# An eight-layer transformer on one core: the second wide layer's value products made during the third mixture, kept in device memory and loaded per half batch

## The chip, the cores and the metric

The kernel runs on one core of one Trainium2 chip. The metric is the device time of one execution in microseconds (us). The engines are TensorE (PE, whose weight loads have rows of their own, PEld), VectorE (DVE), ScalarE (ACT), GpSimd (POOL) and SyncE (SP, which here only issues transfers). An engine name with a q (SPq, ACTq, DVEq, PEldq) is that engine's instruction queue. TensorE's granted clock has two levels in the rows: 1.00 is 2.4 GHz, 0.50 is 1.2 GHz.

## The reference, cut to what matters

x is 8 batches of 256 tokens of width 128, ctx likewise. Four pairs of a cross attention and a feed-forward layer follow each other, each added to x. The change touches the third feed-forward layer (a mixture with one expert per token) and the attention after it:

```python
# third feed-forward layer: every token goes to its best of 8 experts
logits = (x @ w_red) @ wg_n.T
idx = argmax(softmax(logits)); h = gelu(x @ W1[idx] + b1[idx]); o = (h @ W2[idx] + b2[idx]) * max(softmax(logits))
x = x + o
# fourth attention: 16 heads of 64, queries from x, keys and values from ctx
q, k, v = _layernorm(x) @ Wq, ctx @ Wk, ctx @ Wv
x = x + softmax(q @ k.T / 8 + mask) @ v @ Wo
```

The values v = ctx @ Wv depend on the inputs alone, so they can be made at any time after ctx and Wv are on the chip.

## The kernel before, in words

All engines have one program each, written out by hand; semaphores order them. 2048 tokens are 16 tiles of 128 tokens, 8 batches of two tiles. The layers are `raw`, `ffn0`, `rows`, `ffn1`, `bias`, `ffn2`, `keys`, `ffn3`; `ffn2` and `keys` are the two of this case.

**The mixture (`ffn2`).** `tensor2` (PE), `scalar2` (ACT), `vector2` (DVE), `pool2` (POOL) and `routed_sync` (SP). DVE finds each token's expert and its place in a table of 23 slots of 128 tokens, each slot with one expert (`place_all`, L2447), and then the expert of each slot and its bias (`slot_tables`, L2466). POOL scatters the 16 tiles of normalised tokens to `routed_x` in device memory, one indirect transfer per tile (L2502). Meanwhile SP and ACT each load the first weights of every second slot (`first_weights`, L2300): the queue reads the slot's expert number into a register and issues a load of 128 KB. SP waits for all scatters (L2312), and loads the slots' rows `XS` in six transfers (L2315). PE fills its wait with 50 products that nobody reads (L2382), waits for the table (L2384), reads all 23 expert numbers into registers (L2385), waits for the weights and for the first rows, turns the rows (`turn_rows`, L2340), and goes through the slots (`up`, `down`). DVE reads the 23 numbers too (L2538), copies the turned rows and adds the second bias into `OS`, which SP stores to `routed_out` (L2321). POOL gathers the first four tiles back (L2505), and DVE adds the first two to x (`add_routed`, L2483); with these the next layer can begin. The other twelve tiles are gathered and added in the first batch of `keys` (L1246, L1317).

**The wide attention (`keys`).** 8 batches of four steps (u = 0 to 3); a step handles four heads, as two pairs. In a step PE's order (`step`, L1051) is: `scores` of this step's two pairs (L1011), `weighted` of the step two back (probabilities times values, L1046), the queries and keys of a coming pair (`queries_keys`, L977 and L978; call it QK a), the first transposes of the step one back (L1024), a quarter of the values (`values`, L990), the queries and keys of one more pair (QK b), the second transposes, and in step 1 the output product of the batch before (L998). DVE's order is: the maxima of both pairs (L1221), the copy of QK a out of bank 7 (L1191), in step 0 the statistics of the next batch's normalisation (`norm_stats`, L1355), a copy of turned probabilities (L1234), the copy of the values out of bank 6 (L1198), and another copy (L1234). ACT does the exponentials, the copy of QK b (L1108) and half of the turned copies (L1127); POOL scales the probabilities (L1315). Bank 7 holds one QK at a time, so QK b waits for DVE's copy of QK a; bank 4 holds one turned half at a time, so the second transposes wait for DVE's copy of the first (`w_pt`, L1020). Bank 6 is shared by values, `weighted` and `norm`. The values make 32 quarters in the layer, each a product of 128 by 128 with 512 columns in two passes, and each followed by one DVE copy.

Of the kernel before, what the change touches and what calls it, by code (L numbers as in the profile page):

```python
# [25 lines left out]
P = 128  # L26
# [64 lines left out]
def build(nc, w, out, layers):  # L91

    with ExitStack() as ctx:
# [109 lines left out]
        w_av, w_ot = sem("w_av"), sem("w_ot")  # L203
        w_qk, w_qk_out, w_v, w_v_out = sem("w_qk"), sem("w_qk_out"), sem("w_v"), sem("w_v_out")
# [59 lines left out]
        S["W1ALL"] = W1ALL  # L264
# [5 lines left out]


        @block.sync
        def _(sp):
# [17 lines left out]
            for A in layers_attn:  # L291
# [7 lines left out]
                if A.kind == "bias":  # L299

                    sp.wait_ge(stage_done, A.stages - 1)
                    sp.dma_start(ctx_all, ctxT_v).then_inc(ctx_all_in, 16)
                    ffn.clear_routed(sp)
                    if len(plan) > layer_of["ffn2"]:
                        ffn.routed_sync(sp)
                    continue
                with sp.Fori(0, BATCH - 1) as b:
                    sp.wait_ge(ctx_ready, A.ctx + b + 1)
                    sp.dma_start(ctxT_in[:], ctxT_v[:, bass.ts(b + 1, SEQ)]).then_inc(ctx_in, 16)
                    if A.kind == "raw":  # L310
# [634 lines left out]
        def wide_tensor(pe, A, following):  # L945
# [14 lines left out]
            def norm(b):  # L960
                pe.wait_ge(xn_ready, A.xn + TPB * b + TPB)
                if not known_below(b, 1):
                    pe.wait_ge(w_v_out, A.values + 4 * b)
# [64 lines left out]
            def weighted(b, u):  # L1028
# [4 lines left out]
                if u == 0:  # L1033
# [3 lines left out]
                if not (isinstance(b, int) and b == BATCH - 1):  # L1037
                    if u == 1:
                        pe.wait_ge(w_ln_out, A.batches + b + 2)
                    elif u >= 2:  # L1040
# [10 lines left out]
            def step(part, b, u):  # L1051
# [13 lines left out]
                if u < 3:  # L1065
# [21 lines left out]
            values(0, 0, None)  # L1087
# [78 lines left out]
        def wide_vector(dve, A, following):  # L1166
# [70 lines left out]
            def step(part, b, u):  # L1237
# [23 lines left out]
                if u < 3:  # L1261
# [34 lines left out]
            values(0, 0)  # L1296
# [171 lines left out]
def feed_forward(nc, ctx, sb, sem, S, w):  # L1468
# [46 lines left out]
    routed_x, routed_out, W1ALL = S["routed_x"], S["routed_out"], S["W1ALL"]  # L1515
    zrow = sb("zrow", [P, D])
    places, place_f, first_best = sb("places", [P, TILES], U32), sb("place_f", [P, TILES]), sb("first_best", [P, TILES])
    slot_expert = sb("slot_expert", [P, SLOTS], U32)
    XS = W1ALL[:, 0:SLOTS * P].rearrange("p (s d) -> p s d", s=SLOTS)
# [7 lines left out]
    OS = both[:, 0:SLOTS * P].rearrange("p (s d) -> p s d", s=SLOTS)  # L1527
# [51 lines left out]
    w1_in = sem("w1_in")  # L1579
    rows_turned, rowsT_ready = sem("rows_turned"), sem("rowsT_ready")  # L1580
# [707 lines left out]
    WAITING = 50  # L2288
# [16 lines left out]
    def routed_sync(sp):  # L2305


        sp.wait_ge(r_table, 2)

        for s in range(0, SLOTS, 2):  # L2310
            first_weights(sp, s)
# [38 lines left out]
    def tensor2(pe, A):  # L2350
# [30 lines left out]

        for _ in range(WAITING):  # L2382
            pe.matmul(bank[0][:], identB[:], onesB[:].unsqueeze(1).broadcast_to([P, 4, P]), start=True, stop=True)
# [12 lines left out]

    def scalar2(act, A):
# [5 lines left out]
        act.wait_ge(r_table, 2)  # L2403
        for s in range(1, SLOTS, 2):
            first_weights(act, s)
# [102 lines left out]
    def vector2(dve, A, before_last):  # L2508
# [17 lines left out]
        place_all(dve, link)  # L2526
        slot_tables(dve, link)
        dve.wait_ge(r_gate, 1)
# [252 lines left out]
```

## Time and profile before

| | |
|---|---|
| runs of before | 1469.32 us median of 3 (1468.84 to 1473.71) |
| the profiled execution | 1468.57 us, span 1466.8 us from first to last instruction, 30541 instructions |
| busy share of the span | PE 89%, PEld 63%, DVE 67%, ACT 59%, POOL 48% |
| mean granted clock | 0.966 |
| moved by DMA | 30.61 MB, mean 21 GB/s over the span |

The profiled execution lies 0.75 us under the median of the runs, and its span is 1.8 us shorter than its time. All places below are given in us from the span's start. The mixture's fill-in products begin at 954.7, its row transposes at 982.9, and the last slot ends near 1009; `keys` runs from there to about 1346.

### The profile page before, as it was taken

Reading aid. Unit: us, or ns where it says so; the run is one execution under the profiler, and the core shown is the slowest. Engines: PE = TensorE matmul, PEld = TensorE weight load, DVE = VectorE, ACT = ScalarE, POOL = GpSimd, SP = SyncE. Lnnn points to the kernel's source line nnn. Section 1 sums busy time; section 2 is a strip of 40 time slices with the busy share of each in tenths; the row PEclk is TensorE's granted clock in tenths of the full one; section 3 lists DMA queues with packets and bytes.
Section 4 is the critical chain, followed back from the end, with each engine's and each line's share of the span. In section 5 each row is a group of like instructions: output and inputs, shape, how many; then the busy total and the mean of one; then the engine's idle time right before and its main releaser. Section 6 shows DMA issues by size and latency. Waiting matters only on the chain.

```text
span 1466.8 us, 30541 instructions
## 1 busy us (share of the span) xinstructions
PE 1304.3 (89%) x9638; PEld 930.1 (63%) x9638; DVE 986.1 (67%) x3505; ACT 872.7 (59%) x1860; POOL 711.0 (48%) x968
## 2 busy tenths in 40 slices
PE   5998899999999778888887888859799999998998
PEld 2554457777777567777774455537577777776665
DVE  6567377667766689988985555523666667665566
ACT  3666556666666577877864666513566666664421
POOL 5442045555454399999983333041654444543300
PEclk9999999999999989999999999979899999999999
DMA  2007000000000200000000000052000000000000
GB/s 74 16 19 273 10 8 5 1 2 4 4 4 4 85 1 1 1 1 0 1 1 1 1 2 1 2 153 82 21 7 4 4 4 4 4 0 1 1 15 15
DMA packets 25758, 30.61 MB, mean 21 GB/s; under 512 B 4144, under 2 KB 21824, under 8 KB 25152
## 3 DMA queue, kind: packets, MB, share of 16 engines
q1 hardware_dynamic: 23056, 25.87, 5.5%
q0 software_dynamic: 1024, 2.10, 0.5%
q10 hardware_dynamic: 1584, 1.44, 0.4%
q8 instruction: 52, 0.85, 0.3%
q14 instruction: 42, 0.34, 0.1%
HBM read 24.29 MB, written 5.11 MB: 20 GB/s over the span
## 4 chain that ended last, share of the span: by engine, by line
PE 66%; DVE 13%; ACT 8%; issue 7%; POOL 4%; DMA 1%; DVEq 0%; ACTq 0%; SPq 0%; POOLq 0%
PE bank L1011 8%; PE bank L1046 8%; PE bank L1024 6%; PE bank L998 4%; PE bank L977 4%; DVE sb_both L2065 4%; PE bank L978 3%; PE bank L990 3%; PE bank L435 3%; PE bank L492 2%; ACT sb_KM L652 2%; ACT bank L1959 2%; PE bank L2582 2%; PE bank L2098 2%; PE bank L2099 2%
## 5 line engine op out<-in xcount | busy, mean ns | idle before, releaser
L1315 POOL TENSOR_TENSOR sb_both<-sb_both,sb_winv 128x512 f32<-128x512 f32 x256 | 261.0, 1041 | 321.6 <-DVE sb_winv L1227 321.6
L1117 ACT ACTIVATE sb_both<-sb_both,sb_wneg 128x256 f32<-128x256 f32 x512 | 253.0, 495 | 128.2 <-DVE sb_wneg L1221 128.2
L1991 POOL TENSOR_TENSOR sb_KM<-sb_OT 128x1024 f32<-128x1024 f32 x128 | 240.1, 1912 | 17.6 <-DVE sb_QT L2031 7.2
L1221 DVE CUSTOM_DVE_ANT_0 sb_both<-bank,sb_pen 128x256 f32<-128x256 f32 x512 | 182.1, 420 | 0.0
L1879 PE MATMUL bank<-sb_ident,sb_both 128*128 128x128 f32 x1024 | 137.8, 286 | 45.9 <-DVE sb_both L2065 23.6
L2065 DVE SCALAR_TENSOR_TENSOR sb_both<-sb_KM,sb_best,bank 128x1024 f32<-128x1024 f32 x128 | 158.6, 1273 | 14.4 <-ACT bank L1959 13.7
L1959 ACT ACTIVATE bank<-sb_KM 128x1024 f32<-128x1024 f32 x128 | 130.1, 1024 | 48.0 <-DVE sb_both L2065 32.7
L1879 PEld LDWEIGHTS bank<-sb_ident,sb_both 128*128 128x128 f32 x1024 | 119.4, 147 | 59.5 <-DVE sb_both L2065 33.0
L1024 PE MATMUL bank<-sb_ident,sb_both 128*128 128x128 f32 x1024 | 134.9, 275 | 16.8 <-DVE sb_QT L1234 14.4
L1024 PEld LDWEIGHTS bank<-sb_ident,sb_both 128*128 128x128 f32 x1024 | 118.8, 142 | 36.0 <-issue 22.3
L1011 PE MATMUL bank<-sb_KM 64*128 64x256 f32 x1024 | 130.1, 394 | 0.0
L1046 PE MATMUL bank<-sb_QT,sb_VP 128*64 128x256 f32 x1024 | 124.6, 385 | 3.2 <-DVE sb_QT L1234 1.6
L1234 DVE COPY sb_QT<-bank 128x512 f32<-128x512 f32 x128 | 87.9, 687 | 35.5 <-PE bank L1024 34.2
L1011 PEld LDWEIGHTS bank<-sb_KM 64*128 64x128 f32 x1024 | 95.1, 190 | 20.2 <-issue 8.1
L1046 PEld LDWEIGHTS bank<-sb_QT,sb_VP 128*64 128x64 f32 x1024 | 68.6, 136 | 51.0 <-issue 21.9
L1127 ACT ACTIVATE sb_QT<-bank 128x512 f32<-128x512 f32 x128 | 75.2, 587 | 38.5 <-PE bank L1024 38.5
L1117 ACT ACTIVATION_READ_ACCUMULATOR sb_both<-sb_both,sb_wneg 128x1 f32 x512 | 95.9, 187 | 0.0
L1108 ACT ACTIVATE sb_KM<-bank 128x512 f32<-128x512 f32 x64 | 38.3, 598 | 68.4 <-PE bank L978 68.3
L637 ACT ACTIVATE sb_xnT_all<-bank 128x1024 f32<-128x1024 f32 x48 | 49.0, 1022 | 49.4 <-PE bank L441 49.4
L764 DVE TENSOR_REDUCE sb_VP<-bank 128x4 f32<-128x1024 f32 (+1 forms) x48 | 58.7, 1223 | 29.0 <-PE bank L441 28.8
L1191 DVE COPY sb_KM<-bank 128x512 f32<-128x512 f32 x64 | 44.1, 689 | 41.5 <-PE bank L978 41.5
L435 PE MATMUL bank<-sb_QT,sb_outT 32*128 32x512 f32 x384 | 54.2, 634 | 12.4 <-DVE sb_VP L764 5.3
(319 smaller groups left out, 2543.8 us busy)
## 6 DMA issues: line engine op xcount, KB each, us to landing
sb_ctxT_in<-in_ctxT SPq DMA_DIRECT2D x24, 128.0 KB
routed_x<-sb_zrow SPq DMA_DIRECT2D x1, 1472.0 KB, 10.0
sb_W1ALL<-routed_x SPq DMA_DIRECT2D x5, 256.0 KB, 4.8
routed_out<-sb_both SPq DMA_DIRECT2D x5, 256.0 KB, 2.3
sb_XO<-in_ctx SPq DMA_DIRECT2D x8, 128.0 KB, 2.0
sb_WKQ<-in_WKQ SPq DMA_DIRECT2D x1, 1024.0 KB, 8.9
sb_F<-in_F SPq DMA_DIRECT2D x1, 1024.0 KB
sb_W1ALL<-in_ctxT SPq DMA_DIRECT2D x1, 1024.0 KB, 6.0
```

Of the source, the lines that this page charges most:

```text
L435: pe.matmul(bank[r][:], q[rows], keys, start=True, stop=False)
L1011: last = pe.matmul(s[:, h, i, :], QK[rows, t, 0, i * P:(i + 1) * P], QK[rows, t, 1, :], start=True, stop=True)
L1024: last = pe.transpose(bank[4 + i][:, n * P:(n + 1) * P], PRW[:, t % 4, h, i, kt * P:(kt + 1) * P], ident[:])
L1046: last = pe.matmul(bank[6][rows, (t % 2) * SEQ:(t % 2 + 1) * SEQ], VW[:, kt, (2 * t + h) * 64:(2 * t + h + 1) * 64], PTW[:, t % 2, h, kt, ...
L1117: last = act.activation(p, p, ACT.Exp, scale=-1.0, bias=wneg[:, t % 4, h, i:i + 1], accum_out=wsum[:, t % 4, h, i:i + 1])
L1221: dve.tensor_tensor_reduce(PRW[:, t % 4, h, i, :], s[:, h, i, :], mask, -1.0, BIG, ALU.add, ALU.min, wneg[:, t % 4, h, i:i + 1]).then_inc( ...
L1234: dve.tensor_copy(PTW[:, t % 2, :, :, 0:P], bank[4][:].rearrange("p (h i q) -> p h i q", h=2, i=TPB))\
L1315: pool.tensor_tensor(p, p, winv[:, t % 4, :, i:i + 1].broadcast_to([P, 2, SEQ]), ALU.mult).then_inc(w_norm, 1)
L1879: last = pe.matmul(weight_bank(c), gated[:, h % 4, c * P:(c + 1) * P], ident[:], is_transpose=True, start=(h == 0 and c % 4 == 0), stop=(h ...
L1959: act.activation(sig_bank(h), pairsum[:, h % 4, :], ACT.Sigmoid).then_inc(sig_ready, 1)
L1991: pool.tensor_tensor(dst, s[:, h, 0, :].unsqueeze(2).broadcast_to([P, NK, NK]), s[:, h, 1, :].unsqueeze(1).broadcast_to([P, NK, NK]), ALU. ...
L2065: dve.scalar_tensor_tensor(out=gated[:, h % 4, :], in0=pairsum[:, h % 4, :], scalar=best[:, t % 2, h, TOPK - 1:TOPK], in1=sig_bank(h), op0 ...
```

## The change

- In the mixture, PE's 50 fill-in products go. In their place PE makes all values of the next attention: 16 tiles of tokens, two halves of 512 columns each, into banks 2 to 5, two tiles ahead of the copies. ACT copies each low half and DVE each high half into one of four buffers `VS` (`values_out`); a buffer is used again when its store has landed. DVE copies the first half between `place_all` and `slot_tables`, the others after `slot_tables`. After its last product PE waits for all copies, then goes on at the wait for the table.
- SP stores each finished tile, 128 rows of 4 KB, to `keys_values` in device memory: 16 stores of 512 KB. SP and ACT issue the weight loads one by one from the fifth tile on, behind that tile's store or copy. SP waits for all 16 stores ahead of the scatters' wait.
- `XS` moves from `W1ALL` to `both`, the place of `OS`.
- In `keys` no values are made or copied: `values` goes from PE and DVE, 32 products and 32 copies. SP loads the values of a half batch (512 KB, rows of 2 KB) into `VW`: two loads ahead of the layer, behind the key mask's load, and two in each round of its loop, each after `weighted` has read what it overwrites. `weighted` waits for these loads, and `norm` for the copy of `weighted`, as bank 6 no longer holds values.

```diff
+        v_made, v_low, v_high = pre_done, pre_out, n_half
+        v_stored, V_STORED = [x_in, x_rest_in, rowmask_in, const_in], (16, 16, 16, 64)
...
+        def load_values(sp, b, half_):
+
+            cols = slice(half_ * GROUP, (half_ + 1) * GROUP)
+            sp.dma_start(VW[:, :, cols], keys_values[bass.ds(b * SEQ, SEQ), cols].rearrange("(k p) n -> p k n", p=P))\
+              .then_inc(v_in[half_], 16)
...
+                if A.kind == "keys":
+                    load_values(sp, 0, 0)
+                    load_values(sp, 0, 1)
                 with sp.Fori(0, BATCH - 1) as b:
                     sp.wait_ge(ctx_ready, A.ctx + b + 1)
                     sp.dma_start(ctxT_in[:], ctxT_v[:, bass.ts(b + 1, SEQ)]).then_inc(ctx_in, 16)
+                    if A.kind == "keys":
+                        sp.wait_ge(w_av, A.pairs + PAIRS * b + 4)
+                        load_values(sp, b + 1, 0)
+                        sp.wait_ge(w_av, A.pairs + PAIRS * b + PAIRS)
+                        load_values(sp, b + 1, 1)
...
-                pe.wait_ge(w_v_out, A.values + 4 * b)
+                    if A.kind == "keys":
+                        pe.wait_ge(w_ot, heads(b - 1, 1))
+                    else:
+                        pe.wait_ge(w_v_out, A.values + 4 * b)
...
-                if u == 0:
+                if A.kind == "keys":
+                    pe.wait_ge(v_in[u // 2], V_IN[u // 2] + 16 * (b + 1))
+                elif u == 0:
...
-                if u < 3:
+                if A.kind == "keys":
+                    pass
+                elif u < 3:
                     values(b, u + 1, heads_so_far)
...
-    XS = W1ALL[:, 0:SLOTS * P].rearrange("p (s d) -> p s d", s=SLOTS)
+    VS = [W1ALL[:, TOKENS:TOKENS + 1024], W1ALL[:, TOKENS + 1024:TOKENS + 2048],
+          xnT_all[:, 0:1024], xnT_all[:, 1024:2048]]
+    XS = both[:, 0:SLOTS * P].rearrange("p (s d) -> p s d", s=SLOTS)
+    OS = XS
...
     def routed_sync(sp):
-        sp.wait_ge(r_table, 2)
-        for s in range(0, SLOTS, 2):
-            first_weights(sp, s)
+        weights_left = list(range(0, SLOTS, 2))
+        for t in range(TILES):
+            sp.wait_ge(v_low, V_LOW + t + 1)
+            sp.wait_ge(v_high, V_HIGH + t + 1)
+            sp.dma_start(keys_values[t * P:(t + 1) * P, :], VS[t % 4]).then_inc(v_stored[t % 4], 16)
+            if t == 4:
+                sp.wait_ge(r_table, 2)
+            if t >= 4 and weights_left:
+                first_weights(sp, weights_left.pop(0))
+        for n in range(4):
+            sp.wait_ge(v_stored[n], V_STORED[n] + 16 * (TILES // 4))
         sp.wait_ge(r_scattered, 16 * TILES)
...
-        for _ in range(WAITING):
-            pe.matmul(bank[0][:], identB[:], onesB[:].unsqueeze(1).broadcast_to([P, 4, P]), start=True, stop=True)
+        for t in range(TILES):
+            for half_ in range(2):
+                if t >= 2:
+                    pe.wait_ge((v_low, v_high)[half_], (V_LOW, V_HIGH)[half_] + t - 1)
+                pe.matmul(bank[2 + 2 * (t % 2) + half_][:], ctx_all[:, t * P:(t + 1) * P],
+                          WV3[:, half_ * GROUP:(half_ + 1) * GROUP], start=True, stop=True).then_inc(v_made, 1)
+        pe.wait_ge(v_low, V_LOW + TILES)
+        pe.wait_ge(v_high, V_HIGH + TILES)
         pe.wait_ge(r_table, 2)
         experts = [pe.value_load(slot_expert[0:1, s:s + 1], min_val=0, max_val=EXPERTS - 1) for s in range(SLOTS)]
...
+    def values_out(eng, t, half_):
+
+        eng.wait_ge(v_made, V_MADE + 2 * t + half_ + 1)
+        if t >= 4:
+            eng.wait_ge(v_stored[t % 4], V_STORED[t % 4] + 16 * (t // 4))
+        to, src = VS[t % 4][:, half_ * GROUP:(half_ + 1) * GROUP], bank[2 + 2 * (t % 2) + half_][:]
+        if half_ == 0:
+            eng.activation(to, src, ACT.Copy).then_inc(v_low, 1)
+        else:
+            eng.tensor_copy(to, src).then_inc(v_high, 1)
...
-        act.wait_ge(r_table, 2)
-        for s in range(1, SLOTS, 2):
-            first_weights(act, s)
+        for t in range(TILES):
+            values_out(act, t, 0)
+            if t == 4:
+                act.wait_ge(r_table, 2)
+            if t >= 4 and 2 * t - 7 < SLOTS:
+                first_weights(act, 2 * t - 7)
...
         place_all(dve, link)
+        values_out(dve, 0, 1)
         slot_tables(dve, link)
+        for t in range(1, TILES):
+            values_out(dve, t, 1)
```

## Rows read from the trace of the kernel before

**Rows 1.** Busy time of each engine over the span, from the page.
```profile
PE 1304.3 (89%) x9638; PEld 930.1 (63%) x9638; DVE 986.1 (67%) x3505; ACT 872.7 (59%) x1860; POOL 711.0 (48%) x968
```
**Rows 2.** A stretch of `keys`: length, busy PE PEld DVE ACT POOL, clock, DMA share, GB/s.
```profile
1128.00:1162.00 34.00, 33.60 (x236) 24.52 (x235) 24.68 (x108) 23.60 (x78) 17.00 (x27) 1.00 0.01 4
```
**Rows 3.** The chain that ended last, in `keys`: start, length, what.
```profile
1037.75 0.98 POOL sb_W1ALL L2495
...
1084.97 0.88 PE bank L990 x2
...
1151.46 0.48 DVE sb_batch_stats L1359 x2
...
1152.97 0.70 DVE sb_QT L1234
...
1153.81 1.06 PE bank L1024 x8
...
1189.28 0.48 DVE sb_batch_stats L1359 x2
...
1323.37 0.86 PE bank L990 x2
```
**Rows 4.** The chain that ended last, at the end of the mixture's wait.
```profile
977.52 2.22 DMA routed_x<-sb_xn_all,sb_places
979.76 2.98 DMA sb_W1ALL<-routed_x
982.88 0.45 PE bank L2347
```
**Rows 5.** Instructions of the mixture in order of time: PE's fill-in, DVE's slot tables.
```profile
954.75 5.61 PE L2383 MATMUL bank<-sb_onesB,sb_identB 128*128 128x512 bf16 x20
...
957.34 0.32 DVE L2469 TENSOR_TENSOR sb_QT<-sb_QT 128x161 f32<-128x161 f32 x1
...
959.54 0.54 DVE L2480 TENSOR_REDUCE sb_QT<-sb_QT 128x46 f32<-128x368 f32 x1
```
**Rows 6.** PE's queue reads the expert numbers: ns min/median/max, first and last start.
```profile
L2385 PEldq TENSOR_LOAD <-sb_slot_expert x23: 298/308/570, 962.8 to 977.9; - x23
```
**Rows 7.** Instructions in order of time, `keys`: start, length, engine, line.
```profile
1032.23 0.70 PE L977 MATMUL bank<-sb_xnT,sb_WQ 128*128 128x256 f32 x2 [1.08 <-DVE sb_KM L1191]
...
1159.78 0.69 DVE L1191 COPY sb_KM<-bank 128x512 f32<-128x512 f32 x1 [0.54 <-PE bank L978]
...
1160.45 1.04 PE L990 MATMUL bank<-sb_WV,sb_ctxT 128*128 128x512 f32 x2
...
1161.32 0.59 PE L977 MATMUL bank<-sb_xnT,sb_WQ 128*128 128x256 f32 x2
```
**Rows 8.** DVE's copies of the values: ns min/median/max, first and last start.
```profile
L1198 DVE COPY sb_VP<-bank x64: 652/691/693, 192.0 to 1324.3; 128x512 f32<-128x512 f32 x64
```
**Rows 9.** The first stretch of the fill-in, columns as in rows 2.
```profile
954.00:958.00 4.00, 3.83 (x28) 1.84 (x29) 2.98 (x13) 1.79 (x3) 0.00 (x0) 0.62 0.00 0
```
**Rows 10.** DMA issues: weight loads and stores of rows, KB each, us to landing.
```profile
sb_VP<-in_F ACTq DMA_DIRECT2D x4, 128.0 KB
...
routed_out<-sb_both SPq DMA_DIRECT2D x5, 256.0 KB, 2.3
```
**Rows 11.** Three stretches with full DMA engines, columns as in rows 2.
```profile
140.00:145.00 5.00, 3.86 (x36) 2.07 (x40) 4.79 (x22) 2.29 (x2) 0.72 (x1) 1.00 1.03 409
966.00:970.00 4.00, 0.83 (x4) 0.20 (x2) 0.00 (x0) 0.00 (x0) 2.92 (x4) 1.00 0.96 305
506.00:510.00 4.00, 1.57 (x15) 1.38 (x13) 3.24 (x19) 1.54 (x3) 1.96 (x2) 0.99 1.15 363
```
**Rows 12.** The chain that ended last, behind the slots: the first gathers' landing.
```profile
1012.87 4.12 DMA sb_W1ALL<-routed_out,sb_places
```
**Rows 13.** Two stretches of `keys`' first batch, columns as in rows 2.
```profile
1036.00:1041.00 5.00, 3.21 (x16) 1.85 (x14) 3.50 (x21) 4.55 (x18) 4.24 (x5) 1.00 0.09 27
1043.00:1049.00 6.00, 3.08 (x14) 2.61 (x16) 4.29 (x10) 0.60 (x1) 5.24 (x14) 0.50 0.04 11
```

More of the change, by code:

```diff
@@ L203, in build @@
         w_av, w_ot = sem("w_av"), sem("w_ot")
+        v_in = [nat_in, ctx_all_in]
+        V_IN = (16 * BATCH, 16)
+        v_made, v_low, v_high = pre_done, pre_out, n_half
+        V_MADE, V_LOW, V_HIGH = 8, 8, 6 * BATCH
+        v_stored, V_STORED = [x_in, x_rest_in, rowmask_in, const_in], (16, 16, 16, 64)
         w_qk, w_qk_out, w_v, w_v_out = sem("w_qk"), sem("w_qk_out"), sem("w_v"), sem("w_v_out")
@@ L263, in build @@
         S["routed_out"] = nc.dram_tensor("routed_out", [SLOTS * P, D], F32).ap()
-        S["W1ALL"] = W1ALL
+        S["W1ALL"], S["ctx_all"], S["WV3"] = W1ALL, ctx_all, WV3
+        keys_values = nc.dram_tensor("keys_values", [TOKENS, 1024], F32).ap()
+        S["keys_values"] = keys_values
+        S["v_sems"] = v_made, v_low, v_high, v_stored
+        S["v_counts"] = V_MADE, V_LOW, V_HIGH, V_STORED
         ffn = feed_forward(nc, ctx, sb, sem, S, w)
@@ L1039, in weighted @@
                         pe.wait_ge(w_ln_out, A.batches + b + 2)
-                    elif u >= 2:
+                    elif u >= 2 and A.kind == "rows":
                         pe.wait_ge(w_v_out, A.values + 4 * b + 3 + u)
@@ L1086, in wide_tensor @@
             queries_keys(0, 0)
-            values(0, 0, None)
+            if A.kind == "rows":
+                values(0, 0, None)
             queries_keys(0, 1)
@@ L1260, in step @@
                     penalty(b + 1)
-                if u < 3:
+                if A.kind == "keys":
+                    pass
+                elif u < 3:
                     values(b, u + 1)
@@ L1295, in wide_vector @@
             queries_keys(0, 0)
-            values(0, 0)
+            if A.kind == "rows":
+                values(0, 0)
             wide_parts(dve, step)
@@ L1515, in feed_forward @@
     routed_x, routed_out, W1ALL = S["routed_x"], S["routed_out"], S["W1ALL"]
+    ctx_all, WV3, keys_values = S["ctx_all"], S["WV3"], S["keys_values"]
+    VS = [W1ALL[:, TOKENS:TOKENS + 1024], W1ALL[:, TOKENS + 1024:TOKENS + 2048],
+          xnT_all[:, 0:1024], xnT_all[:, 1024:2048]]
     zrow = sb("zrow", [P, D])
@@ L1526, in feed_forward @@
     HID = VP[:].rearrange("p a b c -> p (a b c)")[:, 2048:4096].rearrange("p (s h n) -> p s h n", s=8, h=2)
-    OS = both[:, 0:SLOTS * P].rearrange("p (s d) -> p s d", s=SLOTS)
+    XS = both[:, 0:SLOTS * P].rearrange("p (s d) -> p s d", s=SLOTS)
+    OS = XS
     small = QT[:].rearrange("p a b -> p (a b)")
@@ L1579, in feed_forward @@
     w1_in = sem("w1_in")
+    v_made, v_low, v_high, v_stored = S["v_sems"]
+    V_MADE, V_LOW, V_HIGH, V_STORED = S["v_counts"]
     rows_turned, rowsT_ready = sem("rows_turned"), sem("rowsT_ready")
@@ L2286, in prepare_gate_vector @@
         dve.tensor_copy(gateW[:, 0, :], bank[4][:, 0:8]).then_inc(gate_w_step, 1)
-    WAITING = 50
     UP_HOMES, DOWN_HOMES = (0, 1, 6), (2, 3, 7)
```

## The prediction

> **What bounds the kernel now.** I read the busy times first: PE works for 89% of the span and no other engine for more than 67% [rows 1]. Then the stretches of `keys`: once its first batch is over, PE is busy 33.6 of 34 us at the full clock [rows 2]. That looks as if every product removed were time gained, so I read the chain that ended last there. A quarter of the values is on it with 0.86 us, 21 times from 1084.97 to 1323.37 [rows 3]. Not so in step 0 of a batch that makes statistics: there the chain leaves PE for DVE (QK a's copy, the statistics, the turned copy), and the second transposes wait for that copy [rows 3]. The first batch has one value product on the chain, ahead of its first QK b, and none later; it hangs on POOL's gathers (the first of its later ones at 1037.75 [rows 3]). So 11 of the 32 products bring nothing: that one (QK b waits for the same copy of QK a without it), four in the first batch's steps, and six in later steps with statistics.
>
> In the mixture I read the chain through the wait: scatters to 979.74, the rows' loads, the first transposes at 982.88 [rows 4]. PE's fill-in from 954.75 [rows 5] is not on it, and neither is PE's reading of the 23 expert numbers, the first at 962.8 and the last at 977.9 [rows 6]: both lie beside the scatters.
>
> **The change part by part.**
>
> *Products out of `keys`.* Where a value product stood on the chain, QK b now follows the first transposes at once, but it must wait for DVE's copy of QK a, which frees bank 7. In the step of rows 7 that copy ends at 1159.78 + 0.69 = 1160.47, and the value product, whose place QK b takes, began at 1160.45. I allow 0.05 us for the release, and 0.11 because a QK released by that copy takes 0.70 [rows 7] where others in the order of time take 0.59: its weights can't be loaded ahead. So 0.18 of 0.86 is given back and 0.68 gained. 21 x 0.68 = **14.3 us**. Ends: 21 x 0.86 = 18.1 if the copy never bites, 21 x 0.51 = 10.7 if it bites twice as hard. The 32 DVE copies of 0.69 [rows 8] I put at nothing: DVE is busy 24.7 of 34 us [rows 2], and where it is on the chain, its copy of the values stands behind the one that PE waits for.
>
> *Loads in `keys`.* 16 loads of 0.524 MB are spread over some 300 us, each issued two or more steps (of over 8 us) ahead of the `weighted` that needs it: nothing. The load of the next context stands on SP behind the wait for the batch's last `weighted`; that comes early in step 1, and the context is used at the end of step 2, over 10 us later: nothing either, and some us if that cover went. `norm`'s new wait, for the copy of `weighted` of the same step, is over before the second transposes.
>
> *Products into the mixture.* From 954.9, 32 products of 0.86 us are 27.5, and 1.1 more because the clock is half for some three of the four us from 954 [rows 9]; with one copy of 0.69 behind them the last half is copied at 984.2 at the earliest. The wait they are to fill ends before that, at 982.88. This is the lower end.
>
> *Stores.* A tile's copy needs the buffer of four tiles back, so the last tile waits for store 11 (from 0). The first two products at half clock end at 958.3, and store 0 leaves at about 959; DVE then makes its slot tables, 957.34 to 960.08 before [rows 5], now behind the first copy, so store 1 leaves at 962.4 and a dense stream begins at about 963.5. The weight reads wait for tile 4 and the tables come 1.7 us later; neither is late, as nothing needs the weights before the rows. Until store 11 has landed there must move: 12 x 0.524 = 6.29 MB of stores, 16 of the 23 weights with 0.131 each [rows 10], 2.10, and 16 scatters of 0.066, 1.05, less 0.8 already moved: 8.65 MB. The full engines moved 305, 363 and 409 GB/s in three stretches [rows 11]; I take 363, the one with a large write to device memory (the clearing of `routed_x`). 8.65 MB take 23.8 us, to 987.3. A 256 KB store lands after 2.3 us [rows 10], of which 0.7 is movement at that rate: 1.6 more, and 0.7 for the copy: the last copy ends at **989.6** (986.8 at 409 GB/s, 994.2 at 305). The Trainium skill, page "DMA: Bandwidth & Descriptors", section Specifications, puts the HBM limit of one core at about 358 GB/s; by it the last copy would be 0.3 us later. The stretch at 409 GB/s lies above that limit.
>
> *Expert numbers.* These reads stood beside the scatters. Now they stand on PE's queue behind the wait for all copies. They follow each other at (977.9 - 962.8) / 22 = 0.686 us [rows 6], so 23 take 15.8 us, now in the open: first transposes at 989.6 + 15.8 = 1005.4. The row path is covered by them: 3.0 MB of stores and weights remain at 987.3, 8.3 us, then 1.6 to land and 3.1 from the rows' issue to the first transposes [rows 4] give 1000.3. DVE reads the same numbers behind its own last copy, beside PE. The same page's section "Latency and other measured facts" gives about 600 ns as the floor of such a read, by which 23 would take 13.8 us and the sum fall by 2.0; the row stands nearer. So the transposes come 1005.4 - 982.88 = **22.5 us** later (ends 17.1 and 27.1). What follows is as before, and PE comes to it from a long idle wait at half clock in both.
>
> *Start of `keys`.* Two loads, 1.05 MB, run behind the key mask while the first gathers land in 4.1 us, on the chain [rows 12]. At 363 GB/s they hold the engines for 2.9 us, mostly after those gathers: I take **0.7**, ends 0 and 2.9.
>
> **Sum** against the profiled execution: 1468.57 + 22.5 + 0.7 - 14.3 = 1477.5, a span of 1475.7. The median of the runs shown lies 0.75 above that execution, so 1478. With all ends the forecast reaches from 1468 to 1488.
>
> **The rivals.** (1) *PE's work alone sets `keys`.* PE is busy 33.6 of 34 us [rows 2], so all 32 products count, 27.5 us; the time is 1468.57 + 23.2 - 27.5 = 1464.3, not slower. Place: the second transposes of the steps with statistics, and the first batch. It decides when the gain passes 23.2 us, 27 products' worth. Against it: the chain through DVE in these steps doesn't shorten when a PE product beside it goes [rows 3]. Chance 0.11. (2) *The reads hide* (PE's queue gets through them beside the last stores, or they are quick with fewer queues reading): then the rows set the end, 1000.3, and the time is 5.1 lower, 1472.4. For it: a read itself takes 0.308 of the spacing of 0.686 us [rows 6]. Against it: a wait stands ahead of them. Chance 0.08. (3) *PE, paced by stores, makes its products at half clock*: 3.44 us a tile from 963.5 for 12 tiles, last copy 1005.5, and 1493.4 in all. In `keys`' first batch the clock stayed full over a stretch with PE busy 3.2 of 5 us and was half in one with 3.1 of 6 [rows 13]; the stores should keep PE busier than the first. The Trainium skill's page "TensorE: Matmul & The Clock Gate", section "HAM oscillation — how this bites in real kernels", tells of a kernel whose PE went cold at every wait for a DMA between short bursts; by it this rival would be the case. The first stretch of rows 13 speaks against that. Chance 0.06. (4) The forecast: 0.75.
>
> **How the numbers follow.** A measurement of this kernel can tell about 0.3%, 4.4 us, from no change: 1464.9 to 1473.7. Faster: half of rival 1, 0.06. Same: the rest of it, most of rival 2, and the forecast's low end (fast stores, full credit), 0.15. Slower: 0.79. The range of 1467 to 1490 takes in the forecast with its ends and rival 2, and leaves out most of rivals 1 and 3.
>
> **Right or wrong, in the changed profile.** The last copy into `VS` near 990; PE's 23 reads behind it, some 16 us with PE idle; the first row transposes near 1005, with the rows landed earlier. If the rows land last, the reads hid or the stores are slower than I think. In `keys` a batch (37.8 us from statistics to statistics before [rows 3]) of about 35.8, step 0 no shorter, steps 1 to 3 shorter by 0.7 each, QK b released by DVE's copy. A step 0 that shortens means rival 1; half clock between 965 and 990 means rival 3; a `weighted` that waits for a DMA would show a cost I put at nothing. The forecast is wrong if the transposes come before 997 or the gain in `keys` passes 20 us.

## The result, and the profile after

The changed kernel takes 1486.38 us (median of 6 runs, 1479.24 to 1490.20), the kernel before 1470.91 us beside it: 1.0103 times as long, 95% interval 1.0083 to 1.0122, or 12 to 18 us slower. The forecast was 1478. The profiled execution is the fastest of the six, 1479.24 us with a span of 1477.3, and it is only 10.7 us above that of before. How both numbers go together is the first thing to settle.

Busy time, from the page, beside [rows 1]: PE is busy 6.6 us less in a longer span.

```profile
PE 1297.7 (88%) x9588; PEld 921.3 (62%) x9588; DVE 983.1 (67%) x3489; ACT 881.8 (60%) x1876; POOL 711.4 (48%) x968
```

PE's instructions in order of time where the fill-in stood [rows 5]: the first product of the values.

```profile
951.20 2.05 PE L2431 MATMUL bank<-sb_WV,sb_W1ALL 128*128 128x512 f32 x2
```

It comes 3.55 us earlier than the fill-in at 954.75, behind code that the change does not touch. From here to the end of the span the two kernels take 526.10 and 512.05 us: 14.05 longer, near the middle of what the timed runs say. So stretches are compared from this product on.

The chain that ended last, through the end of the mixture's wait and the start of `keys` (beside [rows 4] and [rows 12]): start, length, what.

```profile
987.97 5.58 DMA keys_values<-sb_xnT_all
993.72 2.95 DMA sb_both<-routed_x
996.67 6.90 issue
1003.57 1.94 PE bank L2392 x8
...
1029.97 2.87 DMA routed_out<-sb_both
1033.10 0.98 POOL sb_W1ALL L2560
1034.39 6.46 DMA sb_W1ALL<-routed_out,sb_places
...
1045.18 0.61 DVE sb_xn L1211 x2
```

The last store takes 5.58 us to land, the rows are there at 996.67, and then PE waits 6.90 us for nothing that a semaphore shows: "issue". Its queue is reading numbers. PE's reads of the expert numbers, ns min/median/max and first and last start, beside [rows 6]:

```profile
L2436 PEldq TENSOR_LOAD <-sb_slot_expert x23: 295/301/1203, 986.9 to 1002.8; - x23
```

They begin when DVE's last copy out of the banks has ended, at 986.1 + 0.69 = 986.8, 35.6 us behind the first product (copies: ns min/median/max, first and last start):

```profile
L2457 DVE COPY sb_xnT_all<-bank x8: 680/691/692, 958.6 to 986.1; 128x512 f32<-128x512 f32 x8
```

A read itself is as short as before; the spacing, (1002.8 - 986.9) / 22 = 0.72 us, is what costs. Behind the slots the first gathers land in 6.46 us, 4.12 before.

Four stretches, columns as in [rows 2]: three of the mixture, and one batch of `keys`.

```profile
958.00:970.00 12.00, 12.00 (x28) 5.05 (x27) 5.43 (x8) 3.58 (x6) 9.25 (x10) 1.00 0.86 308
970.00:987.00 17.00, 11.81 (x25) 3.96 (x23) 5.01 (x8) 4.18 (x7) 3.83 (x4) 1.00 0.98 358
987.00:1003.00 16.00, 0.00 (x0) 0.00 (x0) 0.28 (x2) 0.00 (x0) 0.00 (x0) 0.53 0.69 225
1151.60:1187.40 35.80, 34.72 (x262) 26.78 (x258) 24.26 (x110) 24.71 (x80) 18.62 (x28) 1.00 0.11 33
```

PE is paced by the stores in the second stretch (11.81 of 17 us busy) and idle in the third; in `keys` it is nearly as full as before, in a shorter batch. The second stretch moves 358 GB/s, nearly the forecast's 363. The Trainium skill, page "DMA: Bandwidth & Descriptors", section Specifications, states an HBM limit of about 358 GB/s for one core; this stretch agrees with it, and the 409 GB/s of [rows 11] lie above it.

`keys`' `weighted` products on the chain:

```profile
1151.98 1.88 PE bank L1074 x16
...
1159.85 1.88 PE bank L1074 x16
...
1167.50 1.88 PE bank L1074 x16
...
1176.43 1.88 PE bank L1074 x16
...
1187.73 1.88 PE bank L1074 x16
```

The same of before:

```profile
1130.98 1.88 PE bank L1046 x16
...
1139.54 1.88 PE bank L1046 x16
...
1147.88 1.88 PE bank L1046 x16
...
1156.80 1.88 PE bank L1046 x16
...
1168.81 1.88 PE bank L1046 x16
```

The steps take 7.87, 7.65, 8.93 (the one with statistics) and 11.30 us (with the output product); before they take 8.56, 8.34, 8.92 and 12.01. Three shorten by some 0.7, the one with statistics not at all. And QK b in order of time (beside [rows 7]): DVE's copy of QK a ends at 1154.96 + 0.69 = 1155.65, QK b begins 0.05 later and takes 0.70.

```profile
1154.96 0.69 DVE L1222 COPY sb_KM<-bank 128x512 f32<-128x512 f32 x1 [0.72 <-PE bank L1004]
...
1155.70 0.70 PE L1003 MATMUL bank<-sb_xnT,sb_WQ 128*128 128x256 f32 x2
```

The ledger, us (of the 21 products forecast, one lies ahead of the first output product, 20 behind it), from the starts and ends of these instructions in each trace (`again` is the changed kernel profiled a second time):

| stretch | before | after | again | forecast of the difference |
|---|---|---|---|---|
| start to first product (fill-in) | 954.75 | 951.20 | 954.81 | 0 |
| to the first row transposes | 28.13 | 52.37 | 52.21 | +22.5 |
| to the end of the slots' last sum | 26.37 | 26.37 | 26.16 | 0 |
| to the first output product of `keys` | 78.17 | 80.54 | 80.25 | +0.7 - 0.68 |
| to the last output product | 254.98 | 242.43 | 242.46 | -13.6 (20 x 0.68) |
| to the end of the span | 124.40 | 124.39 | 124.31 | 0 |
| first product to end | 512.05 | 526.10 | 525.39 | +8.9 |

### The profile page after: what moved, and what is told of

The parts are those of the page before. It is cut to its first block, busy times and chain, and to the rows that moved or that the text cites. A ratio compares the mean times of both kernels' runs of the same rounds, so it can differ in the third digit from the quotient of the medians.

```text
span 1477.3 us, 30476 instructions
## 1 busy us (share of the span) xinstructions
PE 1297.7 (88%) x9588; PEld 921.3 (62%) x9588; DVE 983.1 (67%) x3489; ACT 881.8 (60%) x1876; POOL 711.4 (48%) x968
## 4 chain that ended last, share of the span: by engine, by line
PE 64%; DVE 12%; ACT 8%; issue 8%; POOL 5%; DMA 2%; SPq 1%; DVEq 0%; ACTq 0%; POOLq 0%
PE bank L1074 8%; PE bank L1037 8%; PE bank L1050 6%; PE bank L1003 4%; PE bank L1024 4%; POOL sb_KM L2030 4%; PE bank L1004 3%; DVE sb_both L2104 3%; PE bank L458 3%; PE bank L515 2%; ACT sb_KM L675 2%; PE bank L2650 2%; PE bank L2137 2%; PE bank L2138 2%; ACT sb_both L675 2%
## 5 line engine op out<-in xcount | busy, mean ns | idle before, releaser
L1158 ACT ACTIVATE sb_QT<-bank 128x512 f32<-128x512 f32 x128 | 75.3, 588 | 43.8 <-PE bank L1050 43.8
```

## The experiments

In each, the first number is the ratio to the kernel before with its 95% interval; stretches come from its one profile.

**The changed kernel again.** No edit.

> The changed kernel once more, to tell what of the two profiles' difference is the change. In its first profile it reached the first value product 3.55 us earlier than the kernel before reached its fill-in at the same place of the program, in code that the change does not touch. Theory A (the stages ahead of the mixture differ from execution to execution): this profile shows another offset there, while the stretch from the first value product (fill-in) to the end is 14 us longer than before's 512.1 us, within 1. Theory B (the stages ahead are really 3.5 us quicker in the changed kernel): the offset comes again, and the whole is slower by 10 to 11 us, not by 15.

1.0110 (1.0083 to 1.0136). PE's first product:

```profile
954.81 2.05 PE L2431 MATMUL bank<-sb_WV,sb_W1ALL 128*128 128x512 f32 x2
```

The offset is gone (954.81 against 954.75), and the stretch to the end is 13.3 us longer than before's. Theory A holds: the 3.55 us belonged to one execution. A forecast made "against the profiled execution" inherits that much of chance, and the nearness of 1478 to the 1479.24 of the first profile means nothing.

**The mixture's half alone** (the changed kernel with the old code of `keys`; first diff), and **the wide layer's half alone** (the kernel before with the products and copies left out of `keys`; second).

```diff
-                if A.kind == "keys":
-                    load_values(sp, 0, 0)
-                    load_values(sp, 0, 1)
...
-                if A.kind == "keys":
-                    pass
-                elif u < 3:
+                if u < 3:
                     values(b, u + 1, heads_so_far)
```

```diff
+                if A.kind == "keys":
+                    pass
-                if u < 3:
+                elif u < 3:
                     values(b, u + 1, heads_so_far)
```

> Only the mixture's half of the change: the 32 products, copies and stores in the third mixture as in the changed kernel, while the wide layer makes its own values as before and loads none. By the forecast's terms 22.5 us slower than before (ends 17.1 and 27.1); by the changed kernel's trace 24.3. The start of the wide layer should be as before (its first gathers landing in about 4.1 us) if the value loads are what held those of the changed kernel to 6.5; if they land in 6.5 here too, the cause is another.

> Only the wide layer's half of the change: the kernel before with the value products and their copies left out of the second wide layer, and no loads in their place (its weighted sums then use what the values' tile held before, so that part of the computation is missing). By the forecast's term 14.3 us faster than before (ends 10.7 and 18.1), a batch of 35.8 us. By the rival that PE's work alone sets this stage, 27.5 us faster. If it is more than 1 us faster than the gain in the changed kernel (14.9 from first to last step), the loads cost something there.

The mixture alone: 1.0147 (1.0118 to 1.0176), medians 1491.6 against 1469.16, 22.4 us slower. The transposes come 52.20 us behind the first product, as in the changed kernel. Its chain at the start of `keys`:

```profile
1035.38 2.50 DMA routed_out<-sb_both
1038.14 0.98 POOL sb_W1ALL L2541
1039.43 2.55 DMA sb_W1ALL<-routed_out,sb_places
```

The first gathers land in 2.55 us without the value loads, in 6.46 and 6.18 (`again`) with them, and from the end of the slots to the first normalisation there are 11.0 us in place of 15.2 and 15.0. Two other kernels have no value loads ahead of these gathers either: before it is 4.12 and 12.1 us, and with the wide layer alone 3.89 and 11.9. So the loads cost 2 to 4 us of landing; why it is 2.55 here and 4.12 before, no run shows. The wide layer alone (its weighted sums lack the values): 0.990 (0.9873 to 0.9928), a batch of 35.76 us, and 13.55 us less from the fill-in to the end of the span; not 27.5. Its stretch from first to last output product is 242.44 us, as in the changed kernel: the loads cost nothing there. By the profiles, from the first product to the end, the mixture alone makes +22.6 us; 2.3 more if its last layer is set at the 124.4 of before (a clock spell, told at the end), so the two make 24.9 - 13.55 = 11.4. The change makes 14.05 and 13.3. The 2 to 2.7 us that are missing lie where both halves meet, at the start of `keys`: from the slots to the first output product it is 78.2 us before, 79.0 with the mixture alone, 77.2 with the wide layer alone, and 80.5 and 80.3 with both.

**Value loads held back.**

```diff
                 if A.kind == "keys":
+                    sp.wait_ge(xn_ready, A.xn + TPB)
                     load_values(sp, 0, 0)
```

> The changed kernel with the first batch's two value loads held back until the wide layer's first normalised rows are there, so that the first gathers have the DMA engines without them. In the changed kernel the end of the slots and the first normalisation lie 15.2 and 15.0 us apart (two profiles), before 12.1, and with the mixture's half alone (no loads) 11.0. Theory (the loads hold the gathers): about 12 here, 3 us faster than the changed kernel. Rival (what the mixture leaves behind, or the buffers' new place, holds them): 15 here, and no faster. The first weighted sum comes over 25 us behind the loads' new place, so they should not be late.

1.0055 (1.0037 to 1.0073), so faster than the changed kernel. The first gathers land in 2.70 us, and from the slots to the first normalisation it is 11.5 us. But of these some 3.7 us only 1.1 are left at the first output product (79.4 us from the slots, 80.5 in the changed kernel). The chain, before the first batch and in it:

```profile
1042.77 2.70 DMA sb_W1ALL<-routed_out,sb_places
...
1092.69 3.95 DMA sb_W1ALL<-routed_out,sb_places
```

The last gathers of the first batch take 3.95 us to land, and the next batch's load was issued among them. So that load was moved too:

```diff
-                        sp.wait_ge(w_av, A.pairs + PAIRS * b + 4)
+                        sp.wait_ge(w_av, A.pairs + PAIRS * b + 6)
```

> The kernel with the first batch's loads held back, and besides each later batch's first load issued a step later (behind the third weighted sum of the batch ahead in place of the second). With the first loads held back alone, only 1.1 of the 3.6 us gained at the first normalisation were left at the first output product; the second batch's load was issued at 1092.0 there, among the first batch's last gathers, whose landing took 3.95 us, on the chain (2.62 in the changed kernel, where the load came a little behind them). Theory: this second meeting took the gain; here the last gathers land in about 2.6, and the first output product comes some 77 to 78.5 us behind the slots (79.4 with the first loads held back alone, 80.5 in the changed kernel, 79.0 with the mixture alone), and the time is 1 to 2 us below that kernel's. Rival (PE's half clock in the first batch took it): the landing is 2.6, and the first output product still at 79 or later. The batches stay at 35.76.

1.0071 (1.0046 to 1.0096), the same time as with the first loads alone held back. The chain, and PE's scores in order of time:

```profile
1093.89 2.63 DMA sb_W1ALL<-routed_out,sb_places
```

```profile
1077.49 3.78 PE L1038 MATMUL bank<-sb_KM 64*128 64x256 f32 x16
...
1089.11 2.00 PE L1038 MATMUL bank<-sb_KM 64*128 64x256 f32 x16
...
1100.58 2.71 PE L1038 MATMUL bank<-sb_KM 64*128 64x256 f32 x16
```

The landing is 2.63 and the first output product comes at 79.6: the theory fell, and what the rival forecast came. The same 16 products take 2.00 us at the full clock and 3.78 and 2.71 here. The changed kernel has such spells too, in other places of the first batch (2.84, 2.75 and 3.65 us for three such groups), so the clock has to be read on the chain: behind the last gathers the transposes and the scores take 1.94 and 2.64 us here, 1.07 and 1.93 in the changed kernel. That is 1.6 of the 2.9 us by which the way from the first normalisation (11.4 us behind the slots) to the first output product is longer than in the changed kernel; for the rest the clock is argued and not shown. The timed gain of both kernels over the changed one (medians 1481.6 and 1481.9 against 1486.0, not side by side) is larger than the 0.3 to 1 us between their profiles; what the rest is stays open.

**Reads between the products**, and besides **rows without the wait for the stores** (second diff; the wait stands ahead of the value loads there).

```diff
+            if t == 4:
+                pe.wait_ge(r_table, 2)
+            if t >= 4:
+                for s in range(2 * t - 8, min(2 * t - 6, SLOTS)):
+                    experts.append(pe.value_load(slot_expert[0:1, s:s + 1], min_val=0, max_val=EXPERTS - 1))
```

```diff
-        for n in range(4):
-            sp.wait_ge(v_stored[n], V_STORED[n] + 16 * (TILES // 4))
```

> The changed kernel with PE's and DVE's reads of the 23 expert numbers put between the products and copies of tiles 4 to 15, two behind each tile. Theory of the prediction (the reads stand in the open behind the last copy, 15.8 us): the first transposes are set by the rows' path instead, 3.1 us behind the rows' issue at 993.7 on the changed kernel's clock, about 997 in place of 1003.6: 5 to 7 us faster than the changed kernel. Rival (the rows' path itself ends just short of 1003, since their loads took 5.5 us to land beside the last weights): no more than 2 us faster. Second rival (the reads hold PE's queue so that the products come later): the last copy comes some 9 us later and the whole is not faster.

> The kernel with the reads between the products, and besides the rows' loads no longer wait for all stores to land: that wait stands ahead of the value loads. With the reads moved, the chain went from the last copy (37.8 us behind the first product) through the last store's landing (4.1) and the rows' landing (2.9) to the first transposes (45.1). Theory: the rows are issued right behind the last store and land some 4 us behind it, so the transposes come 3 us earlier, at about 42, and the whole is 3 us faster than with the reads moved alone. Rival (the rows' packets queue behind the stores' on the same engines): under 1 us.

Reads between (PE's in the first diff, DVE's likewise between its copies): 1.0072 (1.0046 to 1.0099), medians 5.6 us below the changed kernel's. The chain:

```profile
993.39 4.10 DMA keys_values<-sb_xnT_all
997.65 2.91 DMA sb_both<-routed_x
1000.70 1.94 PE bank L2392 x8
```

No "issue" is left: store, rows, transposes, at 45.1 us behind the first product in place of 52.4. The last copy came 2.1 us later than in the changed kernel (37.75 against 35.63), since DVE's reads stood between its copies. So reads can lie beside products, and that the change left them behind the last copy cost 7.2 us. Rows free: 1.0019 (0.9996 to 1.0041); the transposes come at 43.8, 1.4 us earlier and not 3. The expectation was half wrong: the rows, issued behind the last store, now take 4.75 us to land where they took 2.91. By the profiles, more than that is lost again at the start of `keys`: from the slots to the first output product it is 85.0 us here, 81.9 with the reads between and 80.5 in the changed kernel. The first batch of `keys` differs by some us between kernels with the same code there, and what these 3 us are stays open.

**No stores.**

```diff
-            sp.dma_start(keys_values[t * P:(t + 1) * P, :], VS[t % 4]).then_inc(v_stored[t % 4], 16)
...
-        if t >= 4:
-            eng.wait_ge(v_stored[t % 4], V_STORED[t % 4] + 16 * (t // 4))
```

> The changed kernel without the 16 stores of the values: products and copies stay, the copies wait for no store, and the wide layer loads zeros that were written long before (so its weighted sums lack the values). What the stores cost the mixture: by the prediction's terms the copies then end where PE's products let them, 27.5 + 1.1 + 0.7 = 29.3 us behind the first product (35.6 with stores), and 23 reads of some 0.72 us follow: first transposes at 46.0 in place of 52.3. Rival (the copies are paced by something else, the copies' waits or PE's clock): 50 or later. Second rival (it is the stores that make PE's reads slow, the last of them being moved meanwhile): the reads take under 14 us, and the transposes come at 43.

1.0065 (1.0041 to 1.0090). The chain:

```profile
956.55 29.08 PE bank L2434 x64
985.66 0.70 DVE sb_xnT_all L2458
987.54 2.91 DMA sb_both<-routed_x
990.45 11.21 issue
1001.66 1.94 PE bank L2395 x8
```

PE's products now follow each other without a gap, the last copy ends 29.95 us behind the first product (forecast floor 29.3), and 15.3 us of reads follow: transposes at 45.25. With stores it is 35.6 and 16.7. So of the 24 us by which the transposes came late, the stores account for 5.7 through the copies and 1.4 through slower reads; the rest is products and reads in a row.

**Less of it: half, and three quarters.** Values 2 and 3 of each batch (`half`), or all but value 1 (`three_quarters`), are made in the mixture, with the reads between, the rows free and the first loads held back; the others stay in `keys`. Of the half, the wide layer's steps, and the products of a unit of two tiles:

```diff
-                if A.kind == "keys":
-                    pass
-                elif u < 3:
-                    values(b, u + 1, heads_so_far)
+                if u < 3:
+                    if A.kind == "rows" or u == 0:
+                        values(b, u + 1, heads_so_far)
...
+                pe.matmul(bank[2 + 2 * (g % 2) + kt][:], ctx_all[:, t * P:(t + 1) * P],
+                          WV3[:, GROUP:2 * GROUP], start=True, stop=True).then_inc(v_made, 1)
```

> Only the upper half of the values' columns (values 2 and 3 of each batch, the products of steps 1 and 2) is made in the mixture, by 16 products with 16 copies on ScalarE and 8 stores of 512 KB; values 0 and 1 stay in the wide layer. Reads of PE between the products, those of DVE beside them, rows' loads without the wait for the stores, the first value load held back. By the theory that the mixture's wait hides what fits between its scatters: 14 of the 21 products on the wide layer's chain go, 14 x 0.68 = 9.5 us; the stores are 4.2 MB, half, and with weights and scatters 8.3 MB are moved in some 24 us from 4 us behind the first product, so the transposes come about 30 us behind it, before 28.1: 2 us lost, 7.5 us faster than before. Rival (scatters and weights are slowed by the stores whatever their number): transposes at 35 or more, 3 us faster at most. Second rival (the products left in the wide layer cost more when two of four go, because the copies' order changes): the batch shortens by less than 1.4 us of its 37.8.

Of three quarters, the products of a tile (an odd one has the upper columns only):

```diff
-            for half_ in range(2):
+            for half_ in range(t % 2, 2):
```

> All values but number 1 of each batch are made in the mixture (that one is the product of step 0, which the chain does not feel): 24 products, 6.3 MB of stores, otherwise as with the half. By the theory all 21 products of the chain go, so the batch is as in the changed kernel, 35.75 us, and 13.5 to 14.3 us are gained; step 0 takes 8.9 us with its product as without. Stores, weights and scatters are 10.4 MB, 30 us at 350 GB/s, so the transposes come about 36 us behind the first product: 8 lost, 6 us faster than before. Rival (step 0's product does count beside the others gone): a batch of 36.4, 5 us of the gain lost, no faster than before by more than 1 us.

Then, as edits of these two, the half with its stores first (PE's reads, SP's weights; ScalarE's likewise), and three quarters with fewer reads between PE's products (DVE's likewise):

```diff
-                for s in range(5 * g - 15, min(5 * g - 10, SLOTS)):
+                for s in range(2 * g - 6, 2 * g - 4 if g < 7 else SLOTS):
                     experts.append(pe.value_load(slot_expert[0:1, s:s + 1], min_val=0, max_val=EXPERTS - 1))
...
-            for _ in range(3 if 3 <= g < 7 else 0):
-                first_weights(sp, weights_left.pop(0))
+            if g >= 4:
+                first_weights(sp, weights_left.pop(0))
+        for s in weights_left:
+            first_weights(sp, s)
```

```diff
-                for s in range(2 * t - 8, min(2 * t - 6, SLOTS)):
+                first = 3 * (t // 2 - 2) + (2 if t % 2 else 0)
+                for s in range(first, SLOTS if t == TILES - 1 else first + 2 - t % 2):
```

> The half with another order in the mixture's wait. In the first one the products of units 4 to 7 came 4.3 us apart, each behind five reads on PE's queue, and the last stores stood on SP's queue behind three weight loads each; the rows were issued 30.5 us behind the first product and landed 5.7 later. Here PE makes two reads a unit and the other 13 behind the last product; SP and ScalarE issue one weight load a unit and the rest behind the last store. Theory (queue order, not the engines' bytes, set the end): 8.3 MB at 340 GB/s from 4.4 us on end at 29, the rows are there at some 32, the transposes at 32, 4 us earlier than with the half, so 4 us faster than it. Rival (the bytes set the end already): transposes at 35 or later, less than 1.5 us faster.

> Three quarters with fewer reads between the products: PE two behind an even tile and one behind an odd one (whose single product hides only one), VectorE three a pair of tiles in place of four, the rest of both behind the last copy. Theory (reads in the way of the products set the pace: the chain went over PE's products with issue between them to 25.3 us behind the first): the transposes come at 36 to 37, 1.5 to 2.5 us earlier than the 38.5 of the first one. Rival (10.4 MB at some 340 GB/s, 35 us, set it already): less than 0.7 us.

| | ratio (95%) | first product to transposes | slots to first output product | batch |
|---|---|---|---|---|
| before | 1 | 28.1 | 78.2 | 37.82 |
| half | 0.9964 (0.9948 to 0.9979) | 36.3 | 75.0 | 36.44 |
| half, stores first | 0.9962 (0.9942 to 0.9982) | 33.7 | 76.9 | 36.44 |
| three quarters | 0.9979 (0.9963 to 0.9995) | 38.5 | 77.8 | 35.86 |
| three quarters, fewer reads | 0.9984 (0.9965 to 1.0003) | 39.0 | 77.7 | 35.87 |

Both halves beat both kernels, the one before by 0.4% (medians 1466.4 against 1473.0, and 1463.75 against 1469.0). The batch of the half is 1.38 us shorter, two products of 0.69; that of three quarters lacks 0.1 us to the changed kernel's 35.76, so value 1, the product of the step with statistics, is all but free in `keys`. So the products that paid are those that the chain showed. The transposes came later than expected, 36.3 in place of 30, and the chain of the half shows SP's queue:

```profile
985.31 0.27 SPq L2341
985.61 0.15 SPq L2341
...
986.03 0.34 SPq L2342
986.41 0.44 SPq L2350
986.90 5.66 DMA sb_both<-routed_x
```

Weight reads and stores alternate there up to the rows' issue. With the stores first the rows leave 0.8 us earlier and land in 3.81 us in place of 5.66, the transposes come 2.6 us earlier (4 expected); SP's queue still sets them, with the weights' reads:

```profile
985.09 0.27 SPq L2341
985.81 0.34 SPq L2342
986.19 3.81 DMA sb_both<-routed_x
990.14 1.94 PE bank L2393 x8
```

In the timed runs the two halves can't be told apart. By the profiles, from the first product to the end, the half is 6.8 us shorter than before and the half with the stores first 3.9. Behind the first output product both gain 9.2, and the later transposes take 8.2 and 5.6 of it; in the first, 3.2 more come at the start of `keys` and 2.0 in the last layer, which the edit doesn't touch (a clock spell, told at the end). So the first half's products give only 1 us more than its wait takes, and most of its gain in that profile lies elsewhere. Fewer reads between the products of three quarters brought nothing: there the rival held.

## Why the prediction was wrong

The direction, the stores, the reads and the products out of `keys` went as put there; that the value loads run mostly after the first gathers did not. The sum was 4.4 to 5.1 us short from the first product on, +8.9 against +14.05 and +13.3. Two of its terms were mis-sized, and one was given back in part. (The medians of the timed runs lie 15.5 and, in `again`, 16.9 us apart. 14.05 and 13.3 lie inside their intervals; what the rest is stays open.)

- **Start of `keys`: the step that failed.** "At 363 GB/s they hold the engines for 2.9 us, mostly after those gathers: I take 0.7." The term was 3.1 us and 2.9 in `again`, all of these 2.9 and not 0.7: so much later than before came the first normalisation behind the slots. The loads ran with the gathers and not after them: the gathers landed in 6.46 us, 4.12 before (6.18 in `again`). From there to the first output product it is 65.3 us in both profiles and 66.1 before, 0.8 less for the value product that is gone (0.68 forecast); so 2.4 and 2.1 us are left in the ledger, where next to nothing was forecast. Two experiments show that the loads hold the gathers: `mixture_only`, without them (2.55 us), and `loads_later`, with them moved (2.70). By `loads_later` and `both_later`, only some 1 of the 3.8 us that this frees at the first normalisation is left at the first output product, and by the chain of `both_later` 1.6 us went to PE's clock. The Trainium skill's page "DMA: Bandwidth & Descriptors", section "Issuing engines are not separate DMA queues", says that transfers issued by different engines run on the same 16 DMA engines and interleave. The trace agrees: the gathers are POOL's and the loads SP's, and 0.26 MB of gathers beside them took 2.3 us longer than before, 3.9 longer than in `mixture_only`.
- **First transposes: +24.2 and +24.1, forecast 22.5.** The last copy ended 35.6 and 35.0 us behind the first product, 34.9 forecast; the store sum was sound (the 986.8 that it gives for 409 GB/s comes out at 987.0 by the same steps, and nothing hangs on it). The term that was too small is the reads: 16.7 and 17.3 us from the last copy to the transposes, 15.8 forecast. The last stores and the rows are moved meanwhile; with no stores it is 15.3. That the reads come into the open was right, and `reads_between` shows it: 7.2 us earlier with them moved.
- **Products out of `keys`: 12.55 gained after the first output product, 13.6 forecast.** Each product on the chain gave 0.69 (0.68 forecast), QK b waits for DVE's copy with a release of 0.05 and takes 0.70, step 0 gained nothing. 1.4 us went to PE's clock: the last batch's `weighted` at 1343.56 takes 3.33 us, and 1.95 in the kernel with the reads between. Its stretch is the second of the two shown below.
- **Put at nothing, and nothing:** the loads inside `keys` and the next context behind the new wait on SP (242.43 us from first to last output product, 242.44 in `keys_only` without loads), and the slots (26.4 us in both, 26.2 in `again`).
- **Rivals.** (1) PE's work alone: a batch would have to lose 3.4 us; it lost 2.06, and `keys_only` gained 13.55 us and not 27.5. (2) The reads hide: not in the change, but they do when they are put between the products, and the time then fell by 5.6 us. (3) Half clock in the mixture: the clock was 1.00 from 958 to 987, with PE busy 11.81 of 17 us in the second part.

The two stretches, columns as in [rows 2]. In the first PE is busy 4.36 of 6.5 us; in the second the granted clock is 0.57, almost all of it on the lower of the two levels (1.2 GHz).

```profile
1337.00:1343.50 6.50, 4.36 (x34) 2.76 (x32) 5.07 (x31) 5.59 (x19) 3.73 (x4) 0.96 0.00 0
1343.50:1346.90 3.40, 3.34 (x17) 1.99 (x18) 1.07 (x12) 0.00 (x0) 1.94 (x9) 0.57 0.00 0
```

Of the 4.4 to 5.1 us, some 2.2 are the start of `keys`, 1.6 the transposes and 1.1 the end of `keys`. The time is inside the range given; the likeliest value lies off because a term with the ends 0 and 2.9 was set near its lower end without a row that shows gathers beside more than the key mask's load, and because the floor of the sum was one execution.

## What to carry over

Work moved into a wait is free only as far as the wait's own resources allow: this wait was PE's, but the DMA engines and PE's queue were in use in it, and 8.4 MB of stores and 23 queue reads had no room. Move the part that pays (products on the chain, two of four per batch) and leave the part that costs nothing where it is; less than the whole beat both kernels here, the one before by 0.4%. Queue instructions that wait for nothing (reads of registers) go ahead of the last wait or between products, and a bulk load that is needed late is issued behind the small transfers that are needed now.

## What was not expected of the hardware

The first gathers behind the slots (four of 66 KB) landed in 2.55 to 4.12 us with the key mask's load alone ahead of them (nine kernels, before among them) and in 5.91 to 6.46 us with two value loads of 512 KB issued some 2 us ahead of them besides (the changed kernel twice, `reads_between`, `rows_free`, `no_stores`).

PE's granted clock drops for short spells that lie differently in each kernel's trace, also in code that is the same. The first `weighted` behind `keys`' loop took 3.33 to 3.36 us in six profiles (the changed kernel twice, `keys_only`, `loads_later`, `both_later`, `no_stores`) and 1.95 in the other eight. The last feed-forward layer took 124.3 to 124.6 us from the last output product in some and 122.1 to 122.4 in others (`mixture_only`, `rows_free`, `half`, and both of three quarters). A stretch of the changed kernel in this layer, and the one of `mixture_only` that answers to it, columns as in [rows 2]:

```profile
1360.50:1370.50 10.00, 10.00 (x43) 7.01 (x42) 3.64 (x42) 2.60 (x5) 1.27 (x1) 0.66 0.00 1
```

```profile
1376.90:1386.90 10.00, 9.64 (x49) 5.97 (x47) 5.34 (x56) 4.60 (x8) 2.54 (x2) 1.00 0.00 1
```

In the first PE is busy throughout and the clock is 0.66, in the second it is full. Such spells are worth 1 to 2 us each, as much as the finer terms of this study, and what sets their place stays open.
